# Attention scores of 128 queries as two products of 64 queries with 192 keys

**Profiler page.** How to read it: one execution, slowest core, us unless ns; L and a number is a source line. 1 busy time by engine, 2 the same in 40 slices (tenths; PEclk the granted TensorE clock), 3 DMA queues, 4 the chain that set the end, 5 groups by cost and what they waited for, 6 DMA issues and landing times. The chain is left out here.

```text
span 2654.6 us, 37752 instructions
## 1 busy us (share of the span) xinstructions
PE 2536.9 (96%) x13167; PEld 2031.8 (77%) x13167; DVE 1962.5 (74%) x2856; ACT 1705.4 (64%) x3515; POOL 1252.1 (47%) x875
## 2 busy tenths in 40 slices
PE   6999999999999999999999997899989999999996
PEld 5787787787787787787787776688778888888884
DVE  4877877878878878878878879754476776676677
ACT  5767667667667667667668666899344555545553
POOL 2645545546546546546546644100443454434433
PEclk9999999999999999999999998999999999999998
DMA  5434334334334333333333432443101111001000
GB/s 173 119 102 138 101 112 132 101 117 128 110 118 124 114 117 123 115 115 120 120 114 114 127 121 96 126 118 94 53 22 40 40 40 40 17 25 40 17 1 32
DMA packets 168906, 244.05 MB, mean 92 GB/s; under 512 B 47632, under 2 KB 115344, under 8 KB 158352
## 3 DMA queue, kind: packets, MB, share of 16 engines
q1 hardware_dynamic: 168720, 241.65, 29.6%
HBM read 236.36 MB, written 5.24 MB: 91 GB/s over the span
## 5 line engine op out<-in xcount | busy, mean ns | idle before, releaser
L853 POOL TENSOR_TENSOR in_wl<-ring,in_wh 128x512 fp32r<-128x512 f32 x288 | 428.3, 1491 | 619.9 <-ACT in_wh L644 454.0
L92 PE MATMUL mb<-xh,in_wh 128*128 128x512 f32 x1152 | 478.7, 416 | 3.8 <-POOL in_wl L853 1.5
L955 DVE SCALAR_TENSOR_TENSOR tmp<-mb,cw,tmp 128x511 f32<-128x511 f32 (+2 forms) x480 | 357.3, 747 | 135.1 <-ACT tmp L768 123.1
L94 PE MATMUL mb<-xh,in_wl 128*128 128x512 f32 x1152 | 456.1, 396 | 0.0
L93 PE MATMUL mb<-xl,in_wh 128*128 128x512 f32 x1152 | 455.8, 396 | 0.0
L654 ACT ACTIVATE mix<-mix,msmall 128x128 f32<-128x128 f32 x1024 | 306.2, 388 | 33.5 <-DMA mix<-row_decays 33.3
L768 ACT ACTIVATE tmp<-mb,cw 128x512 f32<-128x512 f32 x160 | 124.4, 778 | 273.3 <-PE mb L94 273.3
L92 PEld LDWEIGHTS mb<-xh,in_wh 128*128 128x128 f32 x1152 | 217.8, 189 | 58.0 <-issue 14.4
L94 PEld LDWEIGHTS mb<-xh,in_wl 128*128 128x128 f32 x1152 | 216.9, 188 | 51.8
L93 PEld LDWEIGHTS mb<-xl,in_wh 128*128 128x128 f32 x1152 | 217.6, 189 | 46.8 <-issue 4.1
L1813 POOL TENSOR_TENSOR qk<-ra,rb 128x512 f32<-128x512 f32 x80 | 103.1, 1289 | 274.3 <-DVE rb L2120 274.3
(11 more groups left out here) (293 smaller groups left out, 6067.4 us busy)
## 6 DMA issues: line engine op xcount, KB each, us to landing
ring<-in_w_in SPq DMA_DIRECT2D x288, 256.0 KB, 3.8
mix<-row_decays SPq DMA_DIRECT2D x64, 1024.0 KB, 6.0
tmp<-exp_rows SPq DMA_DIRECT2D x96, 256.0 KB, 3.9
wraw<-in_w_out SPq DMA_DIRECT2D x64, 256.0 KB, 5.0
wqkv<-in_w_qkv SPq DMA_DIRECT2D x8, 1536.0 KB, 6.3
q<-in_codes SPq DMA_DIRECT2D x14, 768.0 KB, 6.7
am<-in_scales SPq DMA_DIRECT2D x28, 384.0 KB, 5.2
wo<-in_w_o SPq DMA_DIRECT2D x8, 1024.0 KB, 4.7
```

The costliest lines, as they stand in the source:

```text
L92: pe.matmul(out, lh, rh, start=start, stop=False)
L94: return pe.matmul(out, ll, rh, start=False, stop=stop)
L853: pool.tensor_tensor(wl[:, it % 2, :], ring[:, it % RING, :], plain(wh[:, it % 2, :]), ALU.subtract).then_inc(w_low, 1)
L955: ins = dve.scalar_tensor_tensor(out=tmp[:, n % TMP, a:], in0=step_bank[n % 4][:, 0:512 - a], scalar=cw[:, n, TAPS - 1 - a:TAPS - a], in1= ...
```

**Starting point.**

| | before |
|---|---|
| time, median of 3 runs | 2665.63 us (2663.2 to 2667.73) |
| the profiled execution, its own time | 2656.41 us |
| its span in the profile | 2654.6 us |
| TensorE matmul busy | 2536.9 us, 96% |
| TensorE weight load busy | 2031.8 us, 77% |
| VectorE / ScalarE / GpSimd busy | 1962.5 / 1705.4 / 1252.1 us |
| mean granted TensorE clock | 0.988 |

**Computes.**

```python
# 32 query heads and 8 key heads of width 128, window of 128; two sequences of 512 tokens
qg = q.reshape(B, S, 8, 4, 128)
scores = jnp.einsum('bqhgd,bshd->bhgqs', qg, k) * sm_scale
allowed = (j <= i) & (j > i - 128)          # i: query, j: key
scores = jnp.where(allowed, scores, neg)
attn = softmax(scores, axis=-1)
out = jnp.einsum('bhgqs,bshd->bqhgd', attn, v)
```

**Modification.** Where a step has two key tiles, each head's product of 128 queries (t) with 256 keys (tiles t - 1 and t) becomes two. The first takes the lower 64 queries with the first 192 of those keys, and writes partitions 0 to 63 and columns 0 to 191 of the head's 256; the second takes the upper 64 queries with the last 192 keys, and writes partitions 64 to 127 and columns 64 to 255. The two corners that are no longer written, 64 x 64 each, are not read into the result. Steps with one tile keep their product.

```diff
             def scores(s):
 
                 t = s % NT
-                k0 = first_tile(t)
                 pe.wait_ge(roped, OWN * (s // BT_ + 1))
                 ...
                 for h in range(QG):
-                    last = pe.matmul(score_bank[:, h, keys(t)], qk[:, 1 + h, t * P:(t + 1) * P],
-                                     qk[:, 0, (t - 1 + k0) * P:(t + 1) * P], start=True, stop=True)
+                    if not two_tiles(t):
+                        last = pe.matmul(score_bank[:, h, keys(t)], qk[:, 1 + h, t * P:(t + 1) * P],
+                                         qk[:, 0, t * P:(t + 1) * P], start=True, stop=True)
+                        continue
+
+                    for e in range(2):
+                        q0, k0 = t * P + e * HALF, (t - 1) * P + e * HALF
+                        last = pe.matmul(score_bank[e * HALF:(e + 1) * HALF, h, e * HALF:e * HALF + 3 * HALF],
+                                         qk[:, 1 + h, q0:q0 + HALF], qk[:, 0, k0:k0 + 3 * HALF], start=True, stop=True)
                 last.then_inc(sc_mm, 1)
```

More of the change, by code:

```diff
@@ L1930, in keys @@
             return slice(P if t % BT_ == 0 else 0, 2 * P)
-        def first_tile(t):
-            return 1 if t % BT_ == 0 else 0
         def bank_of(u, n):
```

**After the run.** Change in run time: -0.14%.

| | before | after |
|---|---|---|
| time, median of 20 runs each | 2665.11 us (2662.8 to 2669.96) | 2660.6 us (2656.84 to 2666.26) |
| ratio, 95% interval | | 0.9986 (0.998 to 0.9992) |
| the profiled execution, its own time | 2656.41 us | 2658.11 us |
| its span in the profile | 2654.6 us | 2656.3 us |
| TensorE matmul busy | 2536.9 us | 2533.9 us |

A forecast was written before the change was run, and what follows sets the result against it. The prediction took TensorE to bound attention: a two-tile step's scores fall from 1.73 us to some 1.35 (1.30 plus about 0.08 at the edges). 45 steps times 0.40 us is 18 us, off 2665.6: 2647 us, between 2640 and 2655.

The forecast's parts named there:

- the 18 us: Whole kernel: 45 two-tile attention steps times 0.40 us saved, off 2665.6 us; faster by over 0.2% given 0.91.
- TensorE was said to set the time in attention, with slack elsewhere: Attention steps: TensorE busy all 300 of 300 us, VectorE 210, ScalarE 160, so its queue's gains go straight into the end.
- The two column halves were said to run at once: Two-tile scores: halves overlap as at L602, so sixteen instructions at about 0.081 us make 1.30 us.
- The way to a slower end, all sixteen in series: Two-tile scores: sixteen run serially at 0.162 us, adding 0.86 us times 48, to 2707 us; slower given 0.06.
- half a beat more, about 0.08, where the run starts and ends on one half: Edges of a two-tile step's scores: about 0.08 us on top of 1.30, some 1.35 us in all.
- the 0.40 that was taken: Saving per two-tile step, from a stated 0.35 to 0.43 us, multiplied by 45 steps.
- the last three two-tile steps give their gain back: Last three of 48 two-tile steps: idle time beside them, other engines then end last, so only 45 steps count.

**Why the prediction missed.**

The time was forecast as 2647 us and came out at 2660.6: faster, as said, but by a fifth of the 18 us.

TensorE was said to set the time in attention, with slack elsewhere. It does. With the scores cut to 192 keys by full-width products, which leave out 64 keys that the lower queries need but have the same streaming time as the paired halves, the kernel took 2646.69 us, 0.9937 of the kernel before. A full-width product came every 0.216 us with 256 keys and every 0.163 with 192, so eight of them save 0.42 us a step (a step is four query heads of one query tile). That is 19 us in the 45 steps with two key tiles that other products follow, and 17 reached the end. This is what the forecast had priced.

The two column halves were said to run at once, a new product every 0.081 us. They do, on average: two start within 0.01 us of each other, and the pairs follow every 0.163 us. The way to a slower end, all sixteen in series, did not happen.

**The step that failed** is the last term of the sum, "half a beat more, about 0.08, where the run starts and ends on one half". It measured 0.35 us a step. This is the main cause of the outcome: each time TensorE goes from full-width to half-width products and back, the first weight loads in either direction are no longer hidden behind the running product, and 0.35 us is lost, against 0.42 us that the pairing wins. In 45 steps 0.07 us each are left, 3.2 us. With only two of the four heads split, side by side in the queue, the price was still 0.35 us and the kernel went to 1.0014 of the one before; with the same two apart, so that the width changed four times a step in place of twice, it was 0.69 us and 1.0072. The sum had a small slip beside it: 1.30 and 0.08 us are 1.38, which leaves 0.35 us a step, 16 us, and not the 0.40 that was taken.

It could have been read. The forecast took the beat from the inside of a burst of the same form, the product at L602 in the state-space layer, and never looked at its edges. In the kernel before, 38 of the 64 bursts of L602 show the same edge, with 0.37 us of idle time before the weight loads (matmuls, then weight loads; start us, us; in brackets the idle time before):

```profile
1022.42 0.40 PE L94 MATMUL mb<-xh,in_wl 128*128 128x512 f32 x1
1022.75 1.97 PE L602 MATMUL mb<-mix,hs 128*64 128x128 f32 x32
1024.64 1.55 PE L612 MATMUL mb<-tmp,Btok 128*128 128x512 f32 x3
```

```profile
1022.19 0.19 PEld L94 LDWEIGHTS mb<-xh,in_wl 128*128 128x128 f32 x1
1022.74 1.73 PEld L602 LDWEIGHTS mb<-mix,hs 128*64 128x64 f32 x32 [0.37 <-issue]
1024.64 0.30 PEld L612 LDWEIGHTS mb<-tmp,Btok 128*128 128x128 f32 x2 [0.17 <-issue]
```

The first half-width product starts 0.33 us after the previous start, where full-width ones follow every 0.23, as at the scores after the change. From there to the next product's start it is 1.90 us, where sixteen pairs at 0.109 are 1.75. The burst that the forecast read had waited longer in front (0.48 us before the load). So had 25 others, one of them for over 4 us, so the sum of that idle time is no measure of the edge.

The Trainium skill, TensorEngine Tiling (Array Packing), Key Properties, says that changing the tiling mode drains TensorE, while a change of tile within a mode does not. The traces agree as far as they go: the price stands at every change of width (0.35 us for the way there and back), and none is seen between the two halves inside a burst.

The 0.35 us were read from starts: 0.15 us on the way in, 0.20 on the way out. One part is the same at every edge where nothing else was waited for. Counted from the last product's start, the first weight load of the other width comes at that product's own beat and 0.09 us more. It comes at 0.325 us behind full-width products of 512 columns (beat 0.233), at 0.308 behind those of 256 (0.216), at 0.254 behind half-width ones of 192 (0.163), and at 0.201 behind those of 128 (0.109). So the load waits until the running product has had its whole beat, and a little longer. That fits an array that has to run empty, but no run shows what it waits for. That the last three two-tile steps give their gain back was not tested; it is worth at most 3 x 0.12 us.

**What to carry to other kernels.**

Packing narrow products side by side pays by the burst (the narrow products that follow each other in the queue): take what the pairing saves in one burst and subtract 0.35 us for leaving and re-entering the full width, the price measured here with float32 at the full clock. An estimate from the figures here is that more than about 13 half-width instructions of 192 columns, in place of full-width ones of 256, are needed to break even (0.35 / 0.42 of 16). So keep such products together in the queue and do not alternate them with full-width ones. When a rate is taken from a burst that the kernel already has, read the starts of the products before and after it, and the idle time of the weight loads in bursts that wait for nothing else, as well as the beat inside.

**What the hardware showed that was not expected.**

- A change of width costs the same for 4, 8 and 16 half-width instructions in a burst: 0.35, 0.35 and 0.35 us there and back. The products inside were in plain float32, those outside in split float32, in plain, or one of each. Between full-width products of these two kinds there was no price: from the start of the last product before the scores to the start of the second behind them it was 2.19 us before, which is 0.23 + 8 x 0.216 + 0.23.
- At four kinds of edge (512 and 256 columns at full width, 192 and 128 at half width) the first weight load of the other width came 0.09 us after the last product's own beat had passed.
- The halves need not strictly alternate in the queue, as far as the spacing of the starts tells (the records do not name the half). With all eight products of one half ahead of the eight of the other, a second series of starts began with the fifth start of the first, and the sixteen took 12 beats of 0.163 us, where strict alternation takes 8. The kernel took 2688.58 us in its one run, against 2662.77 before.
